# Two-layer attention block on eight cores: cross-attention values with query tokens as output partitions, a moved plan

**Trace summary.** One profiled execution on the slowest core, in us unless ns is written; L12 is line 12 of the kernel. 1 busy time (PEld: TensorE's weight loads), 2 busy tenths in 40 slices (PEclk: granted clock), 3 DMA queues, 4 the chain that ended last, 5 costly groups with the idle time before them and its releaser, 6 DMA issues.

```text
span 143.5 us, 3425 instructions; the slowest of 8 cores (141.5 to 143.5 us)
## 1 busy us (share of the span) xinstructions
PE 136.3 (95%) x1222; PEld 110.8 (77%) x1222; DVE 106.0 (74%) x238; ACT 94.9 (66%) x185; POOL 66.2 (46%) x119
## 2 busy tenths in 40 slices
PE   7899999999999999999999899999999999999992
PEld 7887674768899999987767666555687887889991
DVE  5878567887759999888999987698267622682872
ACT  4024668753789619987897775799612779658960
POOL 7301199951549988993054000000145973938300
PEclk9999999999999999999999975799999999999999
DMA  5899799993000000000000000000000000000002
GB/s 125 194 323 324 202 325 355 331 359 126 2 0 7 0 0 0 0 5 0 5 0 0 0 2 5 0 0 5 0 5 0 2 0 5 0 0 5 0 0 73
DMA packets 2767, 9.98 MB, mean 70 GB/s; under 512 B 448, under 2 KB 768, under 8 KB 2112
## 3 DMA queue, kind: packets, MB, share of 16 engines
q1 hardware_dynamic: 2672, 9.73, 21.7%
q10 hardware_dynamic: 80, 0.05, 0.1%
HBM read 9.51 MB, written 0.26 MB: 68 GB/s over the span
## 4 chain that ended last, share of the span: by engine, by line
PE 70%; DVE 14%; ACT 7%; issue 5%; POOL 3%; DVEq 0%; ACTq 0%; POOLq 0%
PE banks L1153 20%; PE banks L1450 8%; PE banks L1467 5%; PE banks L1384 4%; PE banks L1167 4%; PE banks L1319 3%; DVE negmax_of L1816 3%; ACT probs L1637 3%; PE banks L1409 3%; PE banks L1399 3%; PE banks L1479 3%; PE banks L1216 2%; PE banks L1287 2%; PE banks L1371 2%; PE banks L1274 2%
## 5 line engine op out<-in xcount | busy, mean ns | idle before, releaser
L1816 DVE TENSOR_REDUCE negmax_of<-banks 128x4 f32<-128x1024 f32 x16 | 19.2, 1220 | 1.6 <-PE banks L1274 1.3
L1167 PE MATMUL banks<-filler 128*128 128x128 f32 x112 | 18.4, 310 | 1.0 <-DVE filler L1671 1.0
L1167 PEld LDWEIGHTS banks<-filler 128*128 128x128 f32 x112 | 16.3, 219 | 1.9 <-DVE filler L1671 1.0
L1637 ACT ACTIVATE probs<-banks 128x1024 f32<-128x1024 f32 x16 | 15.3, 1033 | 3.3 <-PE banks L1319 3.2
L1080 POOL TENSOR_TENSOR xs<-xs,rows 128x256 f32<-128x256 f32 x16 | 11.4, 734 | 6.5 <-DVE lo_a L1778 3.6
L1088 POOL TENSOR_TENSOR w_lo<-w,w_hi 128x512 fp32r<-128x512 f32 x8 | 10.0, 1276 | 6.7 <-ACT w_hi L1504 6.7
L1119 POOL TENSOR_TENSOR qs<-extremes 128x8 f32<-128x8 f32 (+1 forms) x2 | 0.4, 201 | 26.5 <-DVE extremes L1950 26.5
L1094 POOL TENSOR_TENSOR hid_lo<-hid,hid_hi 128x256 fp32r<-128x256 f32 x16 | 11.6, 748 | 1.8 <-ACT hid_hi L1658 1.7
L1933 DVE TENSOR_REDUCE ext<-raw 128x1 f32<-128x1024 f32 (+2 forms) x10 | 11.8, 1204 | 0.5 <-DMA raw<-in_w_dram 0.5
L1931 DVE TENSOR_REDUCE ext<-raw 128x1 f32<-128x1024 f32 (+2 forms) x10 | 11.8, 1210 | 0.0
L1653 ACT ACTIVATE hid<-banks,vec 128x256 f32<-128x256 f32 x16 | 7.4, 474 | 5.2 <-PE banks L1153 5.1
(11 more groups left out here) (227 smaller groups left out, 378.9 us busy)
## 6 DMA issues: line engine op xcount, KB each, us to landing
raw<-in_w_dram SPq DMA_DIRECT2D x3, 1024.0 KB, 23.1
w<-in_w_dram SPq DMA_DIRECT2D x2, 1024.0 KB, 11.2
raw<-in_w_dram SPq DMA_DIRECT2D x4, 512.0 KB, 17.7
rows<-in_rows_dram SPq DMA_DIRECT2D x1, 640.0 KB, 14.5
xs<-in_x_dram SPq DMA_DIRECT2D x2, 256.0 KB, 4.7
w<-in_w_dram SPq DMA_DIRECT2D x2, 256.0 KB, 5.4
w<-in_w_dram SPq DMA_DIRECT2D x2, 192.0 KB, 5.4
out_dram<-xs SPq DMA_DIRECT2D x2, 128.0 KB, 1.8
```

Of the source, the lines that this page charges most:

```text
L1167: nc.tensor.matmul(o[:, 0:WARM_N], filler[:], filler[:], start=True, stop=True)
L1637: nc.scalar.activation(dst, o, ACT.Exp, scale=SCALE).then_inc(release(key), 1)
L1816: nc.vector.tensor_reduce(negmax_of[:, g, t, 4 * qd:4 * qd + 4].rearrange("p (h par) -> p par h", par=2), o.rearrange("p par (h k) -> p pa ...
```

**Starting point.**

| | us |
|---|---|
| Time, median of 3 runs | 145.55 (145.25 to 156.34) |
| Profiled execution, its own time | 145.64 |
| Profiled execution, span of the slowest core (core 0) | 143.5 |
| Spans of the other seven cores | 141.5 to 141.9 |
| PE (TensorE matmul) busy | 136.3 (95%) |
| DVE (VectorE) busy | 106.0 (74%) |
| ACT (ScalarE) busy | 94.9 (66%) |
| POOL (GpSimd) busy | 66.2 (46%) |
| of PE: fillers, 112 records | 18.4 |

**Reference program.**

```python
def _L0_xattn_ref(x, y, ...):                 # y: context, 64 rows of 192
    q, k, v = heads(ln1(x) @ Wq), *heads2(ln2(y) @ Wkv)
    x = x + (softmax(q @ k.T * scale) @ v) @ Wproj + bproj
    return x + gelu(ln3(x) @ W1 + b1) @ W2 + b2

def cross_attn(x, ctx, qw, kw, vw, ow, ob):   # all weights fake-quantised to 8 bits
    sim = jnp.einsum('bihd,bjhd->bhij', q, k) * scale
    attn = jax.nn.softmax(sim, axis=-1)
    out = jnp.einsum('bhij,bjhd->bihd', attn, v).reshape(Bq, Nq, D)
    return linear(out, ow, ob)

def _L1_xattn_ref(x, context, ...):
    x = cross_attn(layernorm(x), layernorm(x), q1_w, k1_w, v1_w, o1_w, o1_b) + x   # "sa", 512 keys
    x = cross_attn(layernorm(x), context, q2_w, k2_w, v2_w, o2_w, o2_b) + x        # "xb", 64 keys
    return geglu_ff(layernorm(x), ...) + x
```

**Modification.** The values product of `xb` swaps its operands: the probabilities are the stationary side, so tokens become the output partitions. ScalarE's copies of it and the turning `out1` on TensorE are gone; VectorE divides out of the product's PSUM banks. The order of the weight's columns follows. A constant tile of the sums' negatives in `sa` (`nstack:sa:0`) moves from ScalarE to VectorE. The planner's constants for the activity floor rise, its estimates for the constant tiles change, and every gap before 7.6 us gets one more filler. The sequences of all four engines are new: `set:mask` stands behind the first norm's `lz:a1:0`, GpSimd's `set:vx` behind seven other tasks, the load of the exponential's table in ScalarE just ahead of `v:sa'` (it was behind `mlp0:7'`), and that of Gelu ahead of `out2:xa:0'`.

```diff
-NEG_BY_ACT = (0,)
+NEG_BY_ACT = ()
...
-    set_sel = add(DVE_, "set:sel", 0, 2.3)
-    set_section = add(DVE_, "set:section", 0, 0.85)
+    set_sel = add(DVE_, "set:sel", 0, 1.17)
+    set_section = add(DVE_, "set:section", 0, 1.14)
...
+                if inst == "xb":
+                    add(DVE_, f"out1:xb:{t}", b, 0.6, last[c], free=pair(f"out1:xb:{t}", b))
+                    continue
...
-                    add(PE, pv, b, 1.02 * share, [(ACT_, st, b), (ACT_, f"cv:{inst}", 0)], claim=pair(pv, b))
-                    add(ACT_, pv, b, act_us(2 * w), [(PE, pv, b)], free=pair(pv, b))
-                last.append([(ACT_, f"val:{inst}:{m}:{c}", b) for m in range(F)])
+                    add(PE, pv, b, 1.02 * share, [(ACT_, st, b), (ACT_, f"cv:{inst}", 0)],
+                        claim=[] if m else pair(f"out1:xb:{c}", b), behind=[(PE, f"val:xb:0:{c}", b)] if m else [])
+                last.append([(PE, f"val:{inst}:{m}:{c}", b) for m in range(F)])
...
-WARM_LEAST = 0.45
-
-WARM_LOST = 0.4
+WARM_LEAST = 0.5
+
+WARM_LOST = 0.44
...
+    engine[DVE_] = 1.69
...
-            n = int(gap * (WARM_SHARE if start > WARM_SURE else 1.0) / each)
+            n = int(gap * (WARM_SHARE if start > WARM_SURE else 1.0) / each) + (start < WARM_SURE)
...
+                elif name == "val" and rest[0] == "xb":
+
+                    m, c = int(rest[1]), int(rest[2])
+                    rows_of = (f"out1:xb:{c}", b)
+                    o = bank(rows_of) if m else claim(pe, rows_of)
+                    drained(pe, ("cv:xb", 0))
+                    drained(pe, (f"exp:xb:{m}:{c}", b))
+                    c_, n = columns("xb", c)
+                    for j in range(4):
+                        for hl in range(2):
+                            h, r, a = 8 * m + 2 * j + hl, NK * hl, (4 * m + j) * VS
+                            mm = nc.tensor.matmul(o[:, hl, a:a + VS], xprobs["xb", b][r:r + NK, m, j, c_],
+                                                  vc["xb"][r:r + NK, h * VS:h * VS + VS], start=True, stop=True,
+                                                  tile_position=(r, 0))
+                    if m:
+                        mm.then_inc(done(rows_of), 1)
...
+                    if inst == "xb":
+                        o = filled(dve, key)[:, :, 0:H // 2 * VS].rearrange("p r (h e) -> p r h e", e=VS)
+                        rs = rs.rearrange("p (r h) -> p r h", r=2)
+                        nc.vector.reciprocal(rs, o[:, :, :, HD]).then_inc(S(f"rsum_{inst}{b}{t}"), 1)
+                        dve.wait_ge(S(f"rsum_{inst}{b}{t}"), 1)
+                        nc.vector.tensor_tensor(o_rows[inst, b][:, t, :].rearrange("p (r h d) -> p r h d", r=2, d=HD),
+                                                o[:, :, :, 0:HD], rs.unsqueeze(3).broadcast_to([128, 2, H // 2, HD]),
+                                                ALU.mult).then_inc(release(key), 1)
+                        continue
...
+    order_ = ((h_ % 8 // 4 * 8 + h_ % 4 * 2 + h_ // 8)[:, None] * HD + d_).reshape(-1)
     a["L1_xattn_o2_w"] = a["L1_xattn_o2_w"][:, order_]
```

More of the change, by code:

```diff
@@ L164 @@
          "mlp1": 0.475, "mhi": 0.475, "q:sa": 0.46, "k:sa": 0.46, "stk:q": 0.25, "stk:k": 0.25, "v:sa": 0.94, "max:xa": 0.42, "max:xb": 0.36,
-         "kq:xa": 0.42, "kq:xb": 0.4, "exp:xa": 0.14, "exp:xb": 0.42, "val:xa": 0.45, "val:xb": 0.25, "exp:sa": 0.23,
+         "kq:xa": 0.42, "kq:xb": 0.4, "exp:xa": 0.14, "exp:xb": 0.42, "val:xa": 0.45, "val:xb": 0.5, "exp:sa": 0.23,
          "max:sa": 0.23, "val:sa": 0.43, "lt:a1": 0.46, "lt:a3": 0.46, "lt:b1": 0.46, "lt:b2": 0.25, "lt:b3": 0.25,
@@ L177 @@
 SHARED = {"lz:a1": 2, "lz:a3": 2, "lz:b1": 2, "lz:b2": 1, "lz:b3": 1, "lh": 1, "ll": 1, "neg:sa": 3, "hid": 1, "ctxa": 1, "set:sel": 1, "set:section": 1}
-ROW_TILES = {"max": 1, "exp": 1, "kq": 1, "val:sa": 2, "val:xa": 3, "val:xb": 3, "stk": 4}
+ROW_TILES = {"max": 1, "exp": 1, "kq": 1, "val:sa": 2, "val:xa": 3, "val:xb": 1, "stk": 4}
 SWITCH = 0.2
@@ L509, in graph @@
               "exp": add(ACT_, "table:exp", 0, 1.5, [(ACT_, f"mlp0:{m}", b) for m in range(M) for b in range(G)]),
-              "tanh": add(ACT_, "table:tanh", 0, 1.5, [(ACT_, f"val:xb:{m}:{c}", 0) for m in range(F)
+              "tanh": add(ACT_, "table:tanh", 0, 1.5, [(ACT_, f"exp:xb:{m}:{c}", 0) for m in range(F)
                                                      for c in range(len(sets("xb")))])}
@@ L554 @@
     PE: """
[L555 to L558, removed]
+        ctx:xa lt:a1:0 ck:xa q:xa:0 cv:xa max:xa:0:1 max:xa:1:0 max:xa:0:0 max:xa:1:1 kq:xa:0:1:0 kq:xa:0:0:0 lt:a1:0'
@@ L559 @@
+        ctx:xb neg:xa:0 q:xa:0' exp:xa:0:1:0 kq:xa:1:1:0 exp:xa:1:1:0 max:xa:0:0' max:xa:1:1' kq:xa:1:0:0 max:xa:1:0'
+        exp:xa:1:0:0 exp:xa:0:0:0 max:xa:0:1' val:xa:1:0 val:xa:0:0 neg:xa:0' kq:xa:0:1:0' out1:xa:1 out1:xa:0
+        kq:xa:0:0:0' exp:xa:0:1:0' kq:xa:1:0:0' out2:xa:0 exp:xa:1:0:0' kq:xa:1:1:0' exp:xa:0:0:0' exp:xa:1:1:0'
         out3:xa:0 val:xa:0:0' val:xa:1:0' out3:xa:1 out1:xa:1' out1:xa:0' out2:xa:0' lt:a3:0 out3:xa:0' out3:xa:1'
-        mlp0:1 mlp0:2 mlp0:7 mlp0:3 mlp0:4 lt:a3:0' mlp0:5 mlp0:0 mlp0:6 mlp0:4' mlp0:2' mlp0:1' down0:0 down0:1
@@ L561 @@
[L561 to L575, removed]
+        mlp0:2 mlp0:7 mlp0:1 mlp0:3 mlp0:4 lt:a3:0' mlp0:5 mlp0:0 mlp0:6 mlp0:3' mlp0:2' mlp0:4' mlp0:1' down0:0
@@ new lines @@
+        down0:1 down0:2 ext:0 down0:3 down0:4 spread:0 down0:5 down0:6 down0:7 mlp0:0' mlp0:6' mlp0:5' mlp0:7'
+        down0:0' down0:1' down0:2' lt:b1:0 down0:3' down0:4' down0:5' down0:6' down0:7' q:sa:0 q:sa:1 k:sa:0 k:sa:1
+        stk:q:0 stk:q:1 stk:k:0 stk:k:1 max:sa:0:0:0 stk:k:2 stk:k:3 max:sa:0:1:0 lt:b1:0' max:sa:0:1:1 max:sa:0:0:1
+        v:sa stk:q:2 stk:q:3 max:sa:0:2:1 k:sa:0' k:sa:1' max:sa:0:3:0 max:sa:0:2:0 stk:k:0' max:sa:1:0:0 max:sa:1:0:1
+        v:sa' max:sa:0:3:1 cv:xb stk:k:1' stk:k:3' neg:sa:0 max:sa:1:1:1 stk:k:2' exp:sa:0:0 max:sa:1:1:0 max:sa:1:2:0
@@ new lines @@
+        ck:xb exp:sa:0:1 exp:sa:0:2 neg:sa:1 exp:sa:0:3 max:sa:1:2:1 val:sa:0:0 exp:sa:1:0 exp:sa:1:1 max:sa:1:3:0
+        val:sa:0:1 val:sa:0:2 neg:sa:2 exp:sa:1:2 exp:sa:1:3 max:sa:1:3:1 val:sa:0:3 val:sa:1:0 exp:sa:2:0 exp:sa:2:1
+        exp:sa:2:2 neg:sa:3 val:sa:1:1 val:sa:1:2 val:sa:1:3 exp:sa:2:3 exp:sa:3:0 exp:sa:3:1 val:sa:2:0 val:sa:2:1
+        val:sa:2:2 exp:sa:3:2 exp:sa:3:3 ext:1 val:sa:2:3 val:sa:3:0 val:sa:3:1 val:sa:3:2 val:sa:3:3 spread:1
+        out1:sa:0 out1:sa:1 out2:sa:0 out2:sa:1 out3:sa:0 out3:sa:1 lt:b2:0 lt:b2:1 q:xb:0 q:xb:1 max:xb:0:0
@@ new lines @@
+        max:xb:1:0 max:xb:1:1 max:xb:0:1 kq:xb:0:0 neg:xb:0 kq:xb:0:1 kq:xb:1:0 exp:xb:1:0 neg:xb:1 exp:xb:0:0
+        kq:xb:1:1 exp:xb:0:1 exp:xb:1:1 val:xb:0:0 val:xb:1:0 val:xb:0:1 val:xb:1:1 out2:xb:0 out2:xb:1 out3:xb:0
+        out3:xb:1 lt:b3:0 lt:b3:1 mhi:0 mhi:2 mhi:1 mlp1:2 mlp1:0 mhi:3 mlp1:1 mlp1:3 mhi:5 mlp1:5 mhi:4 mhi:6 mlp1:6
+        mlp1:4 mhi:7 mlp1:7 down1:0:1 down1:1:1 down1:0:0 down1:1:0 down1:2:0 down1:2:1 down1:3:1 down1:3:0 down1:4:1
+        down1:4:0 down1:5:1 down1:5:0 down1:6:0 down1:7:0 down1:6:1 down1:7:1
@@ L576 @@
     """,
     ACT_: """
[L578 to L582, removed]
@@ L583 @@
-        mlp0:5' hhi:5' mlp0:7' table:exp hhi:7' hhi:6' level:0 lt:b1:0 lh:b1:0 level:1 level:2 q:sa:0 level:3 k:sa:0
-        q:sa:1 stk:q:0 k:sa:1 stk:k:0 stk:k:1 stk:q:1 stk:k:3 stk:k:2 lt:b1:0' lh:b1:0' stk:q:2 v:sa level:4 stk:q:3
-        k:sa:0' level:5 level:6 stk:k:0' k:sa:1' level:7 stk:k:1' v:sa' stk:k:2' cv:xb nstack:sa:0 stk:k:3' exp:sa:0:0
+        table:start ctx:xa lt:a1:0 q:xa:0 cv:xa whi:3 lt:a1:0' neg:xa:0 ctx:xb whi:2 whi:0 q:xa:0' exp:xa:0:1:0
+        exp:xa:1:1:0 whi:6 exp:xa:1:0:0 exp:xa:0:0:0 val:xa:1:0 val:xa:0:0 neg:xa:0' whi:7 whi:5 whi:4 exp:xa:0:1:0'
@@ new lines @@
+        whi:1 out2:xa:0 exp:xa:1:0:0' exp:xa:0:0:0' exp:xa:1:1:0' val:xa:0:0' val:xa:1:0' table:gelu out2:xa:0'
+        lt:a3:0 lh:a3:0 mlp0:2 mlp0:7 mlp0:1 hhi:7 mlp0:3 hhi:2 lt:a3:0' lh:a3:0' hhi:3 mlp0:4 mlp0:5 mlp0:0 hhi:5
+        hhi:1 hhi:0 hhi:4 mlp0:6 mlp0:2' mlp0:3' hhi:2' mlp0:1' mlp0:4' hhi:4' hhi:1' hhi:6 hhi:3' mlp0:0' hhi:0'
+        mlp0:7' mlp0:5' mlp0:6' hhi:7' hhi:6' hhi:5' level:0 lt:b1:0 lh:b1:0 level:1 level:2 q:sa:0 q:sa:1 k:sa:0
+        stk:q:0 k:sa:1 stk:k:0 stk:q:1 stk:k:1 level:3 stk:k:2 stk:k:3 lt:b1:0' lh:b1:0' stk:q:2 v:sa stk:q:3 k:sa:0'
@@ L586 @@
+        level:4 stk:k:0' level:5 k:sa:1' table:exp v:sa' stk:k:1' cv:xb stk:k:3' level:6 stk:k:2' level:7 exp:sa:0:0
         exp:sa:0:1 exp:sa:0:2 exp:sa:0:3 exp:sa:1:0 exp:sa:1:1 exp:sa:1:2 exp:sa:1:3 pv:sa:0 exp:sa:2:0 exp:sa:2:1
         exp:sa:2:2 exp:sa:2:3 exp:sa:3:0 exp:sa:3:1 exp:sa:3:2 exp:sa:3:3 pv:sa:2 pv:sa:1 pv:sa:3 out2:sa:0 out2:sa:1
-        lt:b2:0 lt:b2:1 q:xb:0 q:xb:1 level:8 level:9 level:10 neg:xb:0 level:11 exp:xb:0:0 exp:xb:1:0 neg:xb:1
-        level:12 exp:xb:1:1 exp:xb:0:1 val:xb:1:0 val:xb:0:0 val:xb:1:1 val:xb:0:1 level:13 level:14 out2:xb:0
@@ L590 @@
```

(39 more changed lines are left out.)

**After the run.** Change in run time: +1.0%.

| | before | after |
|---|---|---|
| Time, median, us | 145.4 (145.12 to 156.34, 4 runs) | 146.77 (146.15 to 147.27, 4 runs) |
| Profiled execution, its own time, us | 145.64 | 146.15 |
| Its spans, eight cores, us | 141.5 to 143.5 | 143.7 to 144.3 |
| Its mean granted clock | 0.976 on core 0, 0.997 to 1.000 on the others | 0.988 on all eight |
| PE busy, PEld busy, us | 136.3, 110.8 | 137.0, 114.3 |

The kernel became slower: ratio 1.0101, interval 1.0059 to 1.0144. It is no more than 2% and clear of the noise.

What follows compares the result with a forecast made beforehand. Where the change acts, the bound was the second cross-attention's chain through TensorE, ScalarE and VectorE, plus core 0's lowered clock. 145.55 - 0.6 - 1.0 + 0.4 - 0.3 = 144.05 us; predicted 144.0 us, range 142.3 to 145.8.

Steps and rivals of the forecast that it cites:

- The chain shortens by 0.6 us: Second cross-attention, product to turning: without copies and turning, a product of 2.0 us replaces 2.6 us, saving 0.6 us.
- A higher floor of fillers keeps the clock: Self-attention on core 0: more fillers mostly keep the full clock, gaining 1.0 us, half of the 2.0 us lag.
- More fillers cost 0.4 us: TensorE's path: three more filler records, at 0.12 us each where it has no gap, counted as 0.4 us lost.
- the other moves give 0.3 us back: Engine sequences: the remaining reorderings gain 0.3 us, an allowance not read from a profile row.
- The strongest way to a slower kernel: Second cross-attention: product at 72 ns a record, 4.6 us, 2.0 us over the old chain, one core's clock lost; about 147.5 us.

**Why the prediction was wrong.**

The main cause of the measured outcome is the new values product, by two costs. It takes 3.68 us, where the old product, ScalarE's copies and the turning took 2.6 us together. And behind it TensorE's granted clock fell to 1.2 GHz on all eight cores of the profiled execution, so that the output projection took 3.61 us instead of 1.93. Put alone into the kernel before, it gave a ratio of 1.0098, against 1.0101 for the whole change; taken out of the kernel after, it left 0.9963 (0.9913 to 1.0013).

- **The chain shortens by 0.6 us, with a product at 30 ns a record.** This step failed. The bottleneck was seen rightly, and so were the things removed, but the size of the new term was off: 3.68 us over 64 records is 57.5 ns, and the step gave +1.1 us (3.68 less 2.6) for -0.6. The estimate lay between two rows of the kernel before, 20 ns for records that load 32 columns and 72 ns for records that load 128 and stream 128. It was put near the first, while the new records load 128 columns. With 128 streamed columns instead of 17 the product took 3.77 us, so the streaming was never the price: the loads were. The upper row was itself misread: counted from start to start its 16 records take 1.00 us, 62 ns each, and 64 such records would have made 4.0 us. The Trainium skill, in "TensorE: Matmul & The Clock Gate", section "LDWEIGHTS (loading the stationary operand)", says that the time of a load goes by its columns and not its rows, P / 1.2 ns. By that figure 128 columns take 107 ns, and an estimate for two row halves of the array that load side by side is half of it, 53 ns, near the 57.5 ns measured. The trace bears it out as a pace only: it marks each of these loads as 188 ns long, several at once. The Trainium skill, in "TensorEngine Tiling (Array Packing)", section "When to Use Tiling", advises for a streaming side of up to 64 columns to swap the operands and tile by columns. The kernel before had that form (32 loaded, 128 streamed, 1.35 us for 64 records), and the change took the opposite one (3.68 us); the trace agrees.
- **A higher floor of fillers keeps the clock that core 0 lost in self-attention, 1.0 us.** The clock there was indeed full on all cores after. Over many executions the moved plan did keep the clock: in 16 of the kernel before 13 of 128 cores had a mean of 0.982 or less, and none of 128 had less than 0.988 in two kernels that had the new plan but another product (the old one, or the new one with 128 streamed columns). Whether the floor or the new sequences did it is not shown. But the gain was lost elsewhere: the prediction looked for a fallen clock only where one stood in the trace before, and did not ask what the new product would do to it. A fall behind the product stood in the sum as nothing, without a reason. 64 records of 17 streamed columns came just ahead of the fall on every profiled core, and the projection behind took 3.61 us for 1.93; with 128 columns in each, and everything else the same, the clock fell behind it on none.
- **More fillers cost 0.4 us, the other moves give 0.3 us back.** Together this was held to be about nothing. It was a small loss: with the old product in the new plan, cores 0 to 3 took 142.4 us at full clock, against 141.7 us in the kernel before. The product's start moved the same way, by 0.5 us, from 117.07 us on core 1 before to 117.61 on core 3 after. In the time this loss and the kept clock cancel: the change without the new product is not measurably different from the kernel before.
- **The strongest way to a slower kernel, 147.5 us: a product of 4.6 us and the clock still lost on one core in self-attention.** The right direction with both parts changed: the product was shorter than that, the clock was lost in another stage and on all profiled cores, and 146.77 us came of it. The range ended at 145.8 us, and nothing in it stood for a clock that the new product itself brings down.

**What to carry to other kernels.**

When the operands of small matmuls are swapped, price the records by the columns that are loaded: here 64 records with 128 loaded columns cost the same with 17 streamed columns as with 128. Take the pace of a group from its start to the start of the next, since in a short group the last record's own length counts for much (62 ns against 72). Dropping two dependent steps on other engines does not pay if the step that stays becomes longer than all three. And look at what TensorE streams just ahead of an important stage: a stretch that the profile shows as fully busy, but which streams only 17 columns a record, was followed here by a clock of one half.

**What the runs showed of the hardware.**

- TensorE's clock fell with PE and PEld both marked fully busy. With 17 streamed columns a record it fell on 8 of 8 profiled cores in both kernels that had this product as the change writes it; with 128 columns a record, in the same 3.7 us, on none of 8. On core 0 of the kernel before with the new product it fell inside the product, from 1.00 to 0.50 between 119 and 120 us, and in the 4 us ahead of the product (113 to 117) PE was idle for 0.2 us in all. The Trainium skill, in "TensorE: Matmul & The Clock Gate", section "HAM oscillation — how this bites in real kernels", puts the falling clock down to idle gaps between groups of matmuls; here there was no such gap, and the measurement decides.
- The fall comes often, not always: over all executions of the kernel after, 3 of 32 cores kept the clock. What sets these apart is open.
- Records that load 64 x 128 in two row halves take 57.5 ns with 17 streamed columns and 59 ns (3.77 us / 64) with 128: in this form the stream is hidden behind the loads.
- With four filler records behind the third quarter of the product and eight behind the fourth, cores 1 and 2 of one execution kept the clock, cores 0 and 3 lost it before the second group of fillers, and cores 5 to 7 had it low from 121 to 128 us: the same program on the same chip falls on both sides.
